# A fused transformer block in float32: the roots of the slot stage spread from a repeated column, its updates taken in halves, and the up products of the leading expert pair set behind its gate products

## The chip, the cores and the metric

One core of a Trainium2 chip runs the whole program in one launch. TensorE (PE) multiplies; its weight loads are listed apart as PEld. VectorE (DVE), ScalarE (ACT) and GpSimd (POOL) do the elementwise work, and SyncE's queue (SP) issues the DMAs. Every engine works through its own list of instructions strictly in order and waits on semaphores. The metric is the device time of one execution in microseconds (us); less is better.

## The reference

Four residual steps on x (2 x 256 tokens of 128 values), with a context of 2 x 512 tokens: cross attention with 16 heads and rotary keys; an expert layer with 16 experts, each of which chooses its 64 tokens, and a shared expert; three rounds of slot attention in which the tokens are the slots; and a channel mix. The change touches the second and the third.

```python
topk_score, topk_ids = jax.lax.top_k(scores.T, cap)
xin = h[topk_ids]
up = jnp.einsum('ecd,efd->ecf', xin, up_w) + up_b[:, None, :]
g = jnp.einsum('ecd,efd->ecf', xin, gw) + gb[:, None, :]
eo = jax.nn.silu(g) * up
...
for _ in range(NUM_ITERS):
    sn = rmsnorm(slots, slot_norm_w)
    q_proj = sn @ Wq.T
    scores = jnp.einsum('bkd,bmd->bkm', q_proj, k_proj) * SCALE
    attn = jax.nn.softmax(scores, axis=-2)
    attn = attn / (jnp.sum(attn, axis=-1, keepdims=True) + EPS)
    updates = jnp.einsum('bkm,bmd->bkd', attn, v_proj)
    slots = gru_cell(updates, slots, gru_wih, gru_whh, gru_bih, gru_bhh)
```

## The kernel before

All orders are written by hand: each engine has one block of code whose calls stand in the order in which the engine runs them, and each step adds one to a semaphore. In the slot stage a semaphore counts the steps of one engine for one batch entry b (0 or 1), and `at(steps, step, it)` gives the count to wait for; so the lists `PE_STEPS`, `ACT_STEPS` and `DVE_STEPS` must name the steps in the order of the code.

**The leading expert pair.** Experts go in pairs j = 0 to 7, 64 rows each, in the two halves of a tile of 128 rows. The chosen tokens are gathered by products with 0/1 matrices: `one_hots(c)` (L1063) writes `onehot` on DVE for the three groups c of experts (0 to 3, 4 to 7, 8 to 15), four tiles each, and `take(c)` on PE multiplies them into `xinT`. For a pair, `expert_in(j, 0)` is its gate products (`bS<-wexp,xinT`), `expert_in(j, 1)` its up products. DVE adds the biases (`gbuf` L1098, `ubuf` L1106), ACT takes the tanh (`tbuf` L704), DVE makes `abuf` (L1103) and `hbuf` (L1110), and PE turns `hbuf` (`turn_hidden`, `bT<-ident,hbuf`, L1537). Before, DVE writes all twelve tiles of `onehot` ahead of the first `gbuf`, and PE runs, for pair 0: gate products, `take(1)`, `chosen_biases`, `spread_slots`, up products, `row_logits`, then the gate products of pair 1.

**An iteration of the slot stage** (`pe.Fori(0, ITERS)`, L1665), for both b, with the work of b = 1 between that of b = 0. The slots lie transposed as `sT` (128 values x 256 slots).

1. ACT squares them (`sq` L660), PE takes the means (`mean_square`, `bS<-mean_col,sq`), DVE adds epsilon (`ms` L1130), POOL raises to the power -1/2 (`rr` L529): two columns of 128 roots.
2. `hidden` on PE: the three products of the recurrent cell on the old slots (`bK<-sT,small` and `bR<-sT,small` for b = 0, `bV` and `bT` for b = 1).
3. The roots are needed along the free axis, in every row. Before, DVE multiplies the identity by them (`spread` on DVE, `dg` L1136: 128 x 256), and PE multiplies a matrix of ones by `dg` (`spread` on PE, `bS<-dg,ones`). DVE then forms the normalised slots (`sn` L1142).
4. `slot_scores` on PE: four products, one for each tile m of 128 keys (`bS<-sn,k1T`); DVE takes the extreme of each row for a half h of two tiles (`largest`, `nmx` L1148), ACT the exponentials with their sums (`exp_slots`, `e` L742, each followed by a read of the accumulator).
5. `share` on DVE: the reciprocal of two sums (`rden` L1155) and the values scaled by it (`vs` L1157), for one half h.
6. `updates` on PE (`bS<-vs,e`): for each of the two tiles k of 128 slots, the sum over the four m. Before, a call does one k over all m; the first call waits for both halves of `vs` in turn.
7. `totals` on DVE (`de` L1165, `rd` L1168), ACT scales (`utok` L750), PE turns it (`turn_updates`, L1655), ACT copies (`updT` L755), and `gates` on PE adds the cell's other products. ACT takes the gates (`tr` L760, `tz` L763), DVE `rh`, `npre`, `keep`, ACT the candidate (`ncan` L768), DVE `part` and the new `sT` (L1191). `half` (L773, slots halved) and `hnb` (L775, a copy of a recurrent product) are needed only there.

PE is in order: what it waits for in step 3 or 6 of one b holds up everything behind it of both.

Of the kernel before, what the change touches and what calls it, by code (L numbers as in the profile page):

```python
# [44 lines left out]
for _n, _c in _W:  # L45
# [10 lines left out]
            ("mean", "spread", "hidden", "scores0", "scores1", "updates", "turned", "reset", "gates"))  # L56
ACT_STEPS = ("square", "half", "hn", "e0", "e1", "e2", "e3", "u0", "u1", "updT", "r", "z", "n")
DVE_STEPS = ("slots", "ms", "dg", "sn", "mx0", "mx1", "rden0", "vs0", "rden1", "vs1", "de2", "rd2", "rh", "npre", "keep",
# [15 lines left out]
def flamingo_kernel(nc, x_in, ctx_in, vec_in, wkq_in, wv_in, rope_in, wo_in, small_in, bo_in, downb_in,  # L74
                    wexp_in, bexp_in, out):
    stack = ExitStack()
    with stack:
# [133 lines left out]
        dg = [sb(f"dg{b}", 2 * P) for b in range(B)]  # L211
# [324 lines left out]
        def _(act):  # L536
# [220 lines left out]
            def gates_out(b, it):  # L757

                act.wait_ge(slot_pe[b], at(PE_STEPS[b], "reset", it))
                nc.scalar.activation(tr[b][:, :], rB[b][:, 0:S], ACT.Tanh, scale=0.5,  # L760
                                     bias=hbias[:, 0:1]).then_inc(slot_act[b], 1)
                act.wait_ge(slot_pe[b], at(PE_STEPS[b], "gates", it))
                nc.scalar.activation(tz[b][:, :], zB[b][:, 0:S], ACT.Tanh, scale=0.5,  # L763
                                     bias=hbias[:, 1:2]).then_inc(slot_act[b], 1)
# [5 lines left out]

            def hidden_out(b, it):

                nc.scalar.activation(half[b][:, :], sT[b][:, :], ACT.Copy, scale=0.5).then_inc(slot_act[b], 1)  # L773
# [4 lines left out]
            def act_slots(it, last=False):  # L778
                square(1, it)
                for b in range(B):  # L780
                    hidden_out(b, it)
                    exp_slots(b, 0, it)
                    exp_slots(b, 1, it)
                update_out(0, it)
                turned_out(0, it)
                update_out(1, it)
                gates_out(0, it)
                turned_out(1, it)
                candidate(0, it)
                gates_out(1, it)  # L790
# [22 lines left out]
        def _(dve):  # L813
# [249 lines left out]
            def one_hots(c):  # L1063
                lo, hi, _ = takes[c]
                for t in range(TT):
# [5 lines left out]
            for c in range(len(takes)):  # L1071
                one_hots(c)
# [22 lines left out]
            for j in range(EP):  # L1095
# [3 lines left out]
                if j:  # L1099
                    token_rows(j - 1)  # L1100

# [50 lines left out]
            def share(b, h, it):  # L1152

                dve.wait_ge(slot_act[b], at(ACT_STEPS, f"e{2 * h + 1}", it))
                v.reciprocal(rden[b][:, 2 * h:2 * h + 2], den[b][:, 2 * h:2 * h + 2]).then_inc(slot_dve[b], 1)  # L1155
                dve.wait_ge(slot_dve[b], at(DVE_STEPS, f"rden{h}", it))
# [13 lines left out]
            def reset(b, it):  # L1170
                dve.wait_ge(slot_act[b], at(ACT_STEPS, "r", it))
# [3 lines left out]
                dve.wait_ge(slot_act[b], at(ACT_STEPS, "z", it))  # L1175
# [3 lines left out]
            def kept(b, it):  # L1179

                dve.wait_ge(slot_act[b], at(ACT_STEPS, "z", it))
# [3 lines left out]
            def renew(b, it):  # L1185

                dve.wait_ge(slot_act[b], at(ACT_STEPS, "n", it))
# [6 lines left out]
            def dve_slots(it, last=False):  # L1194
                spread(0, it)
                normal_slots(0, it)
                rms(1, it)
                spread(1, it)
# [3 lines left out]
                share(0, 0, it)  # L1202
                share(0, 1, it)
                largest(1, 0, it)
                largest(1, 1, it)
                share(1, 0, it)
                totals(0, it)
                share(1, 1, it)
                totals(1, it)
# [41 lines left out]
        def _(pe):  # L1251
# [324 lines left out]
            for j in range(EP):  # L1576
                if j:
                    turn_hidden(j - 1)
                if j == 0:
                    take(1)  # L1580
# [7 lines left out]
                expert_in(j, 1)  # L1588
# [25 lines left out]
            def mean_square(b, it):  # L1614
                pe.wait_ge(slot_act[b], at(ACT_STEPS, "square", it))
# [16 lines left out]
            def slot_scores(b, it):  # L1632
                pe.wait_ge(slot_dve[b], at(DVE_STEPS, "sn", it))
                for h in range(2):
                    for m in (2 * h, 2 * h + 1):
                        a = b * M + m * P
                        last = mm(work1[b][:, m * S:(m + 1) * S], k1T[:, a:a + P], sn[b][:, :])
                    last.then_inc(slot_pe[b], 1)

            def updates(b, k, it):  # L1640

                for m in range(MT):
                    if k == 0 and m % 2 == 0:

                        pe.wait_ge(slot_dve[b], at(DVE_STEPS, f"vs{m // 2}", it))
                    last = mm(work1[b][:, k * (D + 1):(k + 1) * (D + 1)],
                              e1[b][:, m * S + k * P:m * S + (k + 1) * P],
                              vs[b][:, m * (D + 1):(m + 1) * (D + 1)], m == 0, m == MT - 1)
                if k:
                    last.then_inc(slot_pe[b], 1)  # L1650

            def turn_updates(b, it):
                for k in range(2):
                    pe.wait_ge(slot_act[b], at(ACT_STEPS, f"u{k}", it))
# [102 lines left out]
```

## Time and profile before

| | us |
|---|---|
| median of 3 runs | 259.44 (259.14 to 261.15) |
| the profiled execution's own time | 261.42 |
| its span, first to last instruction | 259.4 |
| PE busy (share of the span) | 230.7 (89%) |
| DVE busy | 191.5 (74%) |
| ACT busy | 122.3 (47%) |
| POOL busy | 32.7 (13%) |
| mean granted clock of PE | 0.987 of full speed |

Busy time counts an instruction from its start to its end. Matmuls overlap: a float32 product is two passes, listed as two MATMULs, and the next pass starts long before the end of the last; so a PE that looks busy for the length of a group may have been held up inside it. Times in the rows are in us from the start of the span. The chain of waits goes back from the last instruction and gives, for each stretch, the work that everything behind it stood in line for. In square brackets a row has the idle time of its engine just before it and what ended it.

### The profile page before, as it was taken

The numbers are of one execution on the slowest core, as the hardware profiler recorded it, in microseconds if no ns is written. First come the engines' busy times: TensorE is split into PE (matmuls) and PEld (weight loads), VectorE is DVE, ScalarE is ACT, GpSimd is POOL, SyncE is SP. The second block draws the span as 40 slices with busy tenths as digits, with TensorE's granted clock in tenths as the row PEclk, the third lists the DMA queues.
The fourth block names the chain that finished last, engine by engine and source line by source line (L and its number), as shares of the span: only waits on it lengthen the run. The fifth ranks groups of instructions, "written<-read, shape, count | busy, mean of one in ns | idle before, by whom it ended". The sixth has DMA issues, their size and how long they took to land.

```text
span 259.4 us, 6201 instructions
## 1 busy us (share of the span) xinstructions
PE 230.7 (89%) x2344; PEld 172.0 (66%) x2344; DVE 191.5 (74%) x442; ACT 122.3 (47%) x258; POOL 32.7 (13%) x50
## 2 busy tenths in 40 slices
PE   6589999989999999999789999998789889789874
PEld 2268778877888988988334455555469668678633
DVE  2888879859998998705699878999456467457594
ACT  2353584655756656704521133342335647546613
POOL 3574300000000000002470000000120020030020
PEclk9779999999999999999999999999999999999999
DMA  5903576999742323102999709100000000000001
GB/s 155 377 6 95 208 262 173 306 257 323 217 156 103 122 82 126 45 3 63 335 320 326 255 0 299 27 0 3 1 0 4 0 0 0 0 1 0 0 0 40
DMA packets 10626, 30.42 MB, mean 117 GB/s; under 512 B 1632, under 2 KB 2416, under 8 KB 10480
## 3 DMA queue, kind: packets, MB, share of 16 engines
q1 hardware_dynamic: 10608, 30.18, 36.0%
q8 instruction: 11, 0.18, 0.3%
q14 instruction: 7, 0.06, 0.1%
HBM read 21.46 MB, written 0.26 MB: 84 GB/s over the span
## 4 chain that ended last, share of the span: by engine, by line
PE 58%; DVE 21%; ACT 7%; DMA 6%; issue 4%; POOL 1%; SPq 1%; POOLq 0%; DVEq 0%; ACTq 0%
PE bS L1253 28%; PE bV L1253 13%; PE bK L1253 6%; PE bR L1253 6%; DMA swapT<-prod 4%; DVE work L1048 2%; DVE top L1046 2%; ACT e L742 2%; PE bT L1537 2%; DMA x_t<-in_x 2%; DVE nmx L1148 1%; PE bT L1253 1%; PE bT L1366 1%; DVE vs L1157 1%; DVE prod L886 1%
## 5 line engine op out<-in xcount | busy, mean ns | idle before, releaser
L588 ACT ACTIVATE ex<-bS 128x1024 f32<-128x1024 f32 x32 | 31.8, 1019 | 10.6 <-PE bS L1253 10.6
L1253 PE MATMUL bV<-vals,ex 128*64 128x65 f32 x960 | 31.3, 223 | 1.2 <-DMA vals<-v_sb 1.2
L1253 PEld LDWEIGHTS bV<-vals,ex 128*64 128x64 f32 x960 | 29.2, 138 | 3.7 <-DMA vals<-v_sb 1.4
L920 DVE TENSOR_SCALAR ex<-ex 128x1024 f32<-128x1024 f32 x32 | 22.2, 695 | 3.6 <-ACT ex L588 3.3
L1253 PE MATMUL bS<-q_hi,k_hi 64*128 64x256 f32 x128 | 20.2, 307 | 1.0 <-ACT ex L588 0.5
L1253 PE MATMUL bS<-q_hi,k_lo 64*128 64x256 f32 x128 | 18.4, 278 | 0.0
L1253 PE MATMUL bS<-q_lo,k_hi 64*128 64x256 f32 x128 | 18.4, 278 | 0.0
L1253 PE MATMUL bS<-wexp,xinT 128*64 128x512 f32 x64 | 16.9, 607 | 0.6 <-ACT xinT L693 0.6
L742 ACT ACTIVATE e<-bS,nmx 128x256 f32<-128x256 f32 x24 | 11.1, 471 | 11.5 <-DVE nmx L1148 11.5
L566 ACT ACTIVATE k_hi<-prod 128x512 fp32r<-128x512 f32 x16 | 10.0, 628 | 13.1 <-DVE prod L893 13.1
L1253 PEld LDWEIGHTS bS<-q_hi,k_hi 64*128 64x128 f32 x128 | 12.4, 185 | 4.5 <-issue 3.6
L498 POOL TENSOR_TENSOR xr<-xve,mhalf 128x2 f32<-128x2 f32 x6 | 4.3, 710 | 85.4 <-DVE xve L1010 85.4
L1253 PE MATMUL bT<-ones,ident 128*128 128x512 f32 (+1 forms) x24 | 13.1, 671 | 1.9 <-POOL ones L444 1.8
L1253 PE MATMUL bS<-vs,e 128*128 128x129 f32 x96 | 13.3, 281 | 1.6 <-DVE vs L1157 1.6
L893 DVE TENSOR_TENSOR prod<-prod,swapT 128x512 f32<-128x512 f32 x16 | 10.9, 684 | 4.1 <-DMA swapT<-prod 4.1
L1253 PEld LDWEIGHTS bS<-vs,e 128*128 128x128 f32 x96 | 11.9, 191 | 2.9 <-DVE vs L1157 2.8
L1253 PEld LDWEIGHTS bS<-q_hi,k_lo 64*128 64x128 f32 x128 | 12.5, 187 | 0.0
L1253 PEld LDWEIGHTS bS<-q_lo,k_hi 64*128 64x128 f32 x128 | 12.5, 186 | 0.0
L1253 PE MATMUL bS<-sn,k1T 128*128 128x256 f32 x48 | 11.7, 386 | 0.5 <-DVE sn L1142 0.5
L607 ACT ACTIVATE oT<-bT 128x256 f32 (+1 forms) x16 | 6.1, 381 | 11.6 <-PE bT L1366 11.5
L704 ACT ACTIVATE tbuf<-gbuf 128x512 f32<-128x512 f32 x8 | 5.1, 632 | 13.2 <-DVE gbuf L1098 13.2
L886 DVE TENSOR_TENSOR prod<-bK,rope 128x1024 f32<-128x1024 f32 x8 | 9.8, 1224 | 0.8 <-POOL k_lo L470 0.2
(310 smaller groups left out, 537.9 us busy)
## 6 DMA issues: line engine op xcount, KB each, us to landing
wexp<-in_wexp SPq DMA_DIRECT2D x16, 768.0 KB, 6.9
vals<-v_sb SPq DMA_DIRECT2D x16, 260.0 KB, 3.5
swapT<-prod SPq DMA_DIRECT2D x32, 128.0 KB, 2.1
wexp<-in_bexp SPq DMA_DIRECT2D x16, 256.0 KB, 9.0
small<-in_small SPq DMA_DIRECT2D x1, 1160.0 KB, 5.4
wkq<-in_wkq SPq DMA_DIRECT2D x1, 896.0 KB, 8.5
ctx_t<-in_ctx SPq DMA_DIRECT2D x2, 256.0 KB, 4.5
wv<-in_wv SPq DMA_DIRECT2D x1, 512.0 KB, 5.6
```

The lines of the kernel that those rows point to most:

```text
L566: nc.scalar.activation(k_hi[b][:, :], ksum[b], ACT.Copy).then_inc(k_h, 1)
L588: nc.scalar.activation(ex[b][:, d * 4 * S:(d + 1) * 4 * S], bS[d][:, :], ACT.Exp, scale=ATT_SCALE).then_inc(exp_s, 1)
L607: nc.scalar.activation(oT[:, bass.ds(p * T + b * S, S)], bT[:, 0:S], ACT.Copy).then_inc(oT_s, 1)
L704: nc.scalar.activation(tbuf[:, :], gbuf[:, :], ACT.Tanh, scale=0.5).then_inc(th_s, 1)
L742: nc.scalar.activation(e1[b][:, m * S:(m + 1) * S], work1[b][:, m * S:(m + 1) * S], ACT.Exp, scale=-1.0, bias=nmx[b][:, m:m + 1], accum_ou ...
L886: v.tensor_tensor(out=prod[b][:, :].rearrange("p (n m) -> p n m", n=2), in0=kbank[b][:, :].unsqueeze(1).broadcast_to([P, 2, M]), in1=rope[ ...
L893: v.tensor_tensor(out=ksum[b], in0=ksum[b], in1=swapT[b][:, :], op=ALU.add).then_inc(k_sum, 1)
L920: v.tensor_scalar(out=part, in0=part, scalar1=EXP_HI, scalar2=EXP_LO, op0=ALU.min, op1=ALU.max).then_inc(clip_s, 1)
L1046: v.max(out=top8[:, :], in_=src[:, :]).then_inc(pick_s, 1)
L1048: v.match_replace(out=work[:, :], in_to_replace=top8[:, :], in_values=src[:, :], imm_value=-1.0)\
L1253: return nc.tensor.matmul(o, a, b, start=start, stop=stop)
L1537: last = nc.tensor.transpose(bT[:, f * P:(f + 1) * P], hbuf[:, f * P:(f + 1) * P], ident[:, :])
```

## The change

1. **Roots by a repeated column.** `dg` and the DVE step `spread` are gone. PE takes each column of `rr`, repeated 128 times, as the stationary operand against the identity: two products of 128 columns in place of one of 256. PE now waits for POOL.
2. **Updates in halves.** A call of `updates` does one half h of the tiles m, for both k. `share` is split into `share` (the reciprocal) and `scale_values`.
3. **Orders.** On PE the scores go half by half, `spread(1)` stands behind the first half of b = 0, and `hidden(1)` moves from ahead of the scores of b = 1 to behind the updates of b = 0. On DVE `largest(1, 0)` moves ahead of `share(0, 1)`. On ACT `half` and `hnb` move behind exponentials, `hnb` of b = 1 to behind `updT` of b = 0.
4. **The leading pair.** Its up products stand right behind its gate products, ahead of `take(1)`. DVE writes the last two tiles of `onehot` later: one behind `gbuf`, one behind `hbuf`.

```diff
+            def halve(b, it):
+                act.wait_ge(slot_dve[b], at(DVE_STEPS, "slots", it))
+                nc.scalar.activation(half[b][:, :], sT[b][:, :], ACT.Copy, scale=0.5).then_inc(slot_act[b], 1)
...
             def act_slots(it, last=False):
                 square(1, it)
-                for b in range(B):
-                    hidden_out(b, it)
-                    exp_slots(b, 0, it)
-                    exp_slots(b, 1, it)
+                exp_slots(0, 0, it)
+                hidden_out(0, it)
+                exp_slots(0, 1, it)
+                halve(1, it)
+                exp_slots(1, 0, it)
+                exp_slots(1, 1, it)
+                halve(0, it)
                 update_out(0, it)
                 turned_out(0, it)
+                hidden_out(1, it)
                 update_out(1, it)
...
-            for c in range(len(takes)):
-                one_hots(c)
+            one_hots(0)
+            one_hots(1)
+            one_hots(2, 0, 2)
...
                 if j:
                     token_rows(j - 1)
+                else:
+                    one_hots(2, 2, 3)
...
+                if j == 0:
+                    one_hots(2, 3)
...
-            def spread(b, it):
-
-                dve.wait_ge(slot_pool[b], at(POOL_STEPS, "rstd", it))
-                v.tensor_tensor(out=dg[b][:, :].rearrange("p (k j) -> p k j", k=2),
-                                in0=ident[:, :].unsqueeze(1).broadcast_to([P, 2, P]), in1=bc(rr[b][:, :], P),
-                                op=ALU.mult).then_inc(slot_dve[b], 1)
...
                 if j == 0:
+                    expert_in(j, 1)
                     take(1)
                     chosen_biases()
...
-                expert_in(j, 1)
+                if j:
+                    expert_in(j, 1)
...
             def spread(b, it):
-                pe.wait_ge(slot_dve[b], at(DVE_STEPS, "dg", it))
-                mm(work1[b][:, 0:S], ones[:, :], dg[b][:, :]).then_inc(slot_pe[b], 1)
+                pe.wait_ge(slot_pool[b], at(POOL_STEPS, "rstd", it))
+                for k in range(2):
+                    last = mm(work1[b][:, k * P:(k + 1) * P], rr[b][:, k:k + 1].broadcast_to([P, P]), ident[:, :])
+                last.then_inc(slot_pe[b], 1)
...
+            def updates(b, h, it):
+
+                pe.wait_ge(slot_dve[b], at(DVE_STEPS, f"vs{h}", it))
+                for k in range(2):
                     for m in (2 * h, 2 * h + 1):
...
```

The first place is PE in an iteration of the slot stage, from the first scores of b = 0 on. `slot_dve0` is the semaphore of DVE's steps for b = 0, `slot_pool1` that of POOL's for b = 1; `bS0`, `sn0`, `vs0` belong to b = 0, and `e10` is the exponentials of b = 0, `e11` those of b = 1. Before:

```order
L1253 MATMUL bS0<-sn0,k1T 128x256 [waits slot_dve0]
L1253 MATMUL bS0<-sn0,k1T 128x256 x3
L1253 MATMUL bS1<-dg1,ones 128x256 [waits slot_dve1]
L1253 MATMUL bV<-sT1,small 128x256 [waits v1_s,slot_dve1]
L1253 MATMUL bV<-sT1,small 128x256
L1253 MATMUL bT<-sT1,small 128x256
L1253 MATMUL bS1<-sn1,k1T 128x256 [waits slot_dve1]
L1253 MATMUL bS1<-sn1,k1T 128x256 x3
```

And now:

```order
L1264 MATMUL bS0<-sn0,k1T 128x256 [waits slot_dve0]
L1264 MATMUL bS0<-sn0,k1T 128x256
L1264 MATMUL bS1<-ident,rr1 128x128 [waits slot_pool1]
L1264 MATMUL bS1<-ident,rr1 128x128
L1264 MATMUL bS0<-sn0,k1T 128x256 [waits slot_dve0]
L1264 MATMUL bS0<-sn0,k1T 128x256
L1264 MATMUL bS1<-sn1,k1T 128x256 [waits slot_dve1]
```

The spread of b = 1 moved up by two products and waits for POOL, and the three products of `hidden(1)` are no longer in this stretch.

The second place is PE in the same iteration, at the updates (a REGISTER_ALU row works out a count to wait for). Before:

```order
L1253 MATMUL bS0<-vs0,e10 128x129 [waits slot_dve0]
L1253 MATMUL bS0<-vs0,e10 128x129
L1645 REGISTER_ALU
L1253 MATMUL bS0<-vs0,e10 128x129 [waits slot_dve0]
L1253 MATMUL bS0<-vs0,e10 128x129 x5
L1253 MATMUL bS1<-vs1,e11 128x129 [waits slot_dve1]
L1253 MATMUL bS1<-vs1,e11 128x129
L1253 MATMUL bS1<-vs1,e11 128x129 [waits slot_dve1]
L1253 MATMUL bS1<-vs1,e11 128x129
```

And now:

```order
L1264 MATMUL bS0<-vs0,e10 128x129 [waits slot_dve0]
L1264 MATMUL bS0<-vs0,e10 128x129 x3
L1656 REGISTER_ALU
L1264 MATMUL bS0<-vs0,e10 128x129 [waits slot_dve0]
L1264 MATMUL bS0<-vs0,e10 128x129 x3
L1264 MATMUL bV<-sT1,small 128x256 [waits v1_s,slot_dve1]
L1264 MATMUL bV<-sT1,small 128x256
L1264 MATMUL bT<-sT1,small 128x256
L1264 MATMUL bS1<-vs1,e11 128x129 [waits slot_dve1]
L1264 MATMUL bS1<-vs1,e11 128x129 x3
```

`hidden(1)` now stands between the updates of the two b, and each wait for a half of `vs` has four products behind it.

The third place is DVE at the leading pair. Before:

```order
L1067 TENSOR_TENSOR onehot<-iota1,slotT 128x256 x7
L1067 TENSOR_TENSOR onehot<-iota1,slotT 128x512 x4
L1098 TENSOR_TENSOR gbuf<-bS0,wexp 128x512 [waits gu_ps,w_ready]
L1103 SCALAR_TENSOR_TENSOR abuf<-tbuf,gbuf 128x512 [waits th_s]
L1106 TENSOR_TENSOR ubuf<-bS0,wexp 128x512 [waits gu_ps]
L1110 TENSOR_TENSOR hbuf<-abuf,ubuf 128x512 [waits ub_s,am_s]
```

And now:

```order
L1076 TENSOR_TENSOR onehot<-iota1,slotT 128x256 x7
L1076 TENSOR_TENSOR onehot<-iota1,slotT 128x512 x2
L1108 TENSOR_TENSOR gbuf<-bS0,wexp 128x512 [waits gu_ps,w_ready]
L1076 TENSOR_TENSOR onehot<-iota1,slotT 128x512
L1115 SCALAR_TENSOR_TENSOR abuf<-tbuf,gbuf 128x512 [waits th_s]
L1118 TENSOR_TENSOR ubuf<-bS0,wexp 128x512 [waits gu_ps]
L1122 TENSOR_TENSOR hbuf<-abuf,ubuf 128x512 [waits ub_s,am_s]
L1076 TENSOR_TENSOR onehot<-iota1,slotT 128x512
```

Two of the wide tiles moved from ahead of `gbuf` to behind it and behind `hbuf`.

## Rows read from the trace of the kernel before

**Rows 1.** Busy time by stage: stretch, length, busy us (instructions) of PE, PEld, DVE, ACT, POOL.

```profile
144.00:151.00 7.00, 6.13 (x34) 2.76 (x35) 6.02 (x13) 1.30 (x4) 0.00 (x0) 1.00 0.53 159
209.02:227.35 18.33, 15.89 (x88) 13.30 (x88) 11.09 (x33) 10.57 (x34) 1.54 (x2) 1.00 0.00 0
```

**Rows 2.** The chain of waits through the leading pair: start, length, engine and work.

```profile
148.07 1.03 PE bS L1253 x4
149.13 0.70 DVE ubuf L1106
149.92 0.70 DVE hbuf L1110
```

**Rows 3.** Instructions in order of time at the leading pair: start, length, engine, line, work.

```profile
141.81 5.18 DVE L1067 TENSOR_TENSOR onehot<-iota,slotT 128x256 fp32r<-128x256 f32 x12
...
144.37 1.08 PE L1253 MATMUL bS<-wexp,xinT 128*64 128x512 f32 x4 [0.56 <-ACT xinT L693]
...
146.91 0.69 DVE L1098 TENSOR_TENSOR gbuf<-bS,wexp 128x512 f32<-128x512 f32 x1
...
148.29 0.69 DVE L1103 SCALAR_TENSOR_TENSOR abuf<-tbuf,gbuf 128x512 f32<-128x512 f32 x1 [0.70 <-ACT tbuf L704]
...
149.11 1.06 PE L1253 MATMUL bS<-wexp,xinT 128*64 128x512 f32 x4
...
150.67 0.66 PE L1537 MATMUL bT<-ident,hbuf 128*128 128x128 f32 x4 [0.50 <-DVE hbuf L1110]
```

**Rows 4.** Instructions in order of time, second iteration, from the means to the scores.

```profile
209.02 0.61 PE L1253 MATMUL bS<-mean_col,sq 128*128 128x1 f32 x4 [0.87 <-ACT sq L660]
...
209.91 0.84 POOL L529 TENSOR_TENSOR rr<-ms,mhalf 128x2 f32<-128x2 f32 x1 [14.96 <-DVE ms L1130]
...
210.44 0.59 PE L1253 MATMUL bR<-sT,small 128*128 128x256 f32 x2
...
210.78 0.42 DVE L1136 TENSOR_TENSOR dg<-ident,rr 128x256 f32<-128x256 f32 x1
...
211.26 0.70 PE L1253 MATMUL bS<-dg,ones 128*128 128x256 f32 x2 [0.23 <-DVE dg L1136]
...
212.00 0.42 DVE L1142 TENSOR_TENSOR sn<-bS,sT 128x256 f32<-128x256 f32 x1 [0.79 <-PE bS L1253]
212.34 0.16 DVE L1130 TENSOR_SCALAR ms<-bS 128x2 f32<-128x2 f32 x1
...
212.47 1.99 PE L1253 MATMUL bS<-sn,k1T 128*128 128x256 f32 x8 [0.18 <-DVE sn L1142]
212.57 0.70 POOL L529 TENSOR_TENSOR rr<-ms,mhalf 128x2 f32<-128x2 f32 x1 [1.83 <-DVE ms L1130]
```

**Rows 5.** The same view, second iteration, from the updates to the next means.

```profile
217.76 1.95 PE L1253 MATMUL bS<-vs,e 128*128 128x129 f32 x16
...
220.05 0.71 PE L1253 MATMUL bS<-vs,e 128*128 128x129 f32 x4 [0.34 <-DVE vs L1157]
...
220.96 0.71 PE L1253 MATMUL bS<-vs,e 128*128 128x129 f32 x4 [0.20 <-DVE vs L1157]
...
222.82 0.16 DVE L1165 TENSOR_SCALAR de<-bS 128x2 f32<-128x2 f32 x1 [1.92 <-PE bS L1253]
...
227.35 0.61 PE L1253 MATMUL bS<-mean_col,sq 128*128 128x1 f32 x4 [0.87 <-ACT sq L660]
```

**Rows 6.** The instructions on the tile onehot: ns of one, least/median/most.

```profile
L1067 DVE TENSOR_TENSOR onehot<-iota,slotT x12: 418/421/687, 141.8 to 146.3; 128x256 fp32r<-128x256 f32 x8, 128x512 fp32r<-128x512 f32 x4
```

**Rows 7.** The instructions on the tile rr: ns of one, least/median/most.

```profile
L529 POOL TENSOR_TENSOR rr<-ms,mhalf x6: 697/699/841, 191.7 to 230.9; 128x2 f32<-128x2 f32 x6
```

**Rows 8.** The chain of waits, second iteration, from the second extremes of b = 0 to its `vs`.

```profile
215.28 0.69 DVE nmx L1148
...
217.25 0.43 DVE vs L1157
```

**Rows 9.** Weight loads by form: busy us, mean ns of one, idle before.

```profile
L1253 PEld LDWEIGHTS bS<-vs,e 128*128 128x128 f32 x96 | 11.9, 191 | 2.9 <-DVE vs L1157 2.8
```

More of the change, by code:

```diff
@@ L55 @@
 PE_STEPS = (("mean", "hidden", "spread", "scores0", "scores1", "updates", "turned", "reset", "gates"),
-            ("mean", "spread", "hidden", "scores0", "scores1", "updates", "turned", "reset", "gates"))
-ACT_STEPS = ("square", "half", "hn", "e0", "e1", "e2", "e3", "u0", "u1", "updT", "r", "z", "n")
-DVE_STEPS = ("slots", "ms", "dg", "sn", "mx0", "mx1", "rden0", "vs0", "rden1", "vs1", "de2", "rd2", "rh", "npre", "keep",
+            ("mean", "spread", "scores0", "scores1", "hidden", "updates", "turned", "reset", "gates"))
+ACT_STEPS = (("square", "e0", "e1", "hn", "e2", "e3", "half", "u0", "u1", "updT", "r", "z", "n"),
+             ("square", "half", "e0", "e1", "e2", "e3", "hn", "u0", "u1", "updT", "r", "z", "n"))
+DVE_STEPS = ("slots", "ms", "sn", "mx0", "mx1", "rden0", "vs0", "rden1", "vs1", "de2", "rd2", "rh", "npre", "keep",
              "part")
@@ L210, in flamingo_kernel @@
         rr = [sb(f"rr{b}", 2) for b in range(B)]
-        dg = [sb(f"dg{b}", 2 * P) for b in range(B)]
         sn = [sb(f"sn{b}", S) for b in range(B)]
@@ L1062, in _, with one_hots @@
             dve.wait_ge(par_s, PAR_IOTA)
-            def one_hots(c):
+            def one_hots(c, first=0, end=TT):
                 lo, hi, _ = takes[c]
-                for t in range(TT):
+                for t in range(first, end):
                     a = t * E * CAP
@@ L1202, in dve_slots @@
                 share(0, 0, it)
+                scale_values(0, 0, it)
+                largest(1, 0, it)
                 share(0, 1, it)
-                largest(1, 0, it)
+                scale_values(0, 1, it)
                 largest(1, 1, it)
                 share(1, 0, it)
+                scale_values(1, 0, it)
                 totals(0, it)
                 share(1, 1, it)
+                scale_values(1, 1, it)
                 totals(1, it)
@@ L1628, in spread, with slot_scores @@
             def spread(b, it):
-                pe.wait_ge(slot_dve[b], at(DVE_STEPS, "dg", it))
-                mm(work1[b][:, 0:S], ones[:, :], dg[b][:, :]).then_inc(slot_pe[b], 1)
-            def slot_scores(b, it):
-                pe.wait_ge(slot_dve[b], at(DVE_STEPS, "sn", it))
-                for h in range(2):
-                    for m in (2 * h, 2 * h + 1):
[L1636 to L1649, printed above, removed]
+                pe.wait_ge(slot_pool[b], at(POOL_STEPS, "rstd", it))
+                for k in range(2):
+                    last = mm(work1[b][:, k * P:(k + 1) * P], rr[b][:, k:k + 1].broadcast_to([P, P]), ident[:, :])
+                last.then_inc(slot_pe[b], 1)
+            def slot_scores(b, h, it):
+                pe.wait_ge(slot_dve[b], at(DVE_STEPS, "sn", it))
+                for m in (2 * h, 2 * h + 1):
+                    a = b * M + m * P
+                    last = mm(work1[b][:, m * S:(m + 1) * S], k1T[:, a:a + P], sn[b][:, :])
+                last.then_inc(slot_pe[b], 1)
+            def updates(b, h, it):
+                pe.wait_ge(slot_dve[b], at(DVE_STEPS, f"vs{h}", it))
+                for k in range(2):
+                    for m in (2 * h, 2 * h + 1):
+                        last = mm(work1[b][:, k * (D + 1):(k + 1) * (D + 1)],
+                                  e1[b][:, m * S + k * P:m * S + (k + 1) * P],
+                                  vs[b][:, m * (D + 1):(m + 1) * (D + 1)], m == 0 and k == 0, m == MT - 1 and k == 1)
+                if h:
                     last.then_inc(slot_pe[b], 1)
@@ L1669, in _ @@
                 mean_square(1, it)
-                slot_scores(0, it)
+                slot_scores(0, 0, it)
                 spread(1, it)
-                hidden(1, it)
-                slot_scores(1, it)
+                slot_scores(0, 1, it)
+                slot_scores(1, 0, it)
+                slot_scores(1, 1, it)
                 updates(0, 0, it)
                 updates(0, 1, it)
+                hidden(1, it)
                 updates(1, 0, it)
```

29 lines of the change are left out of this document (15 added, 14 removed).

## The prediction

> **What bounds the kernel now.** I read the busy time by stage first [rows 1]. In the second iteration of the slot stage PE is busy for 15.89 of 18.33 us, DVE for 11.09, ACT for 10.57. So PE is what three such iterations are made of, and what can be won in one is its lost time: 2.44 us that show as idle, and what is lost inside groups. At the leading pair PE is busy for 6.13 of 7.00.
>
> Then the chain of waits at the leading pair [rows 2]: it leaves PE at the up products, goes through `ubuf` and `hbuf` on DVE and comes back to PE at the turn of `hbuf`. The order of time says why [rows 3]: the gate products of pair 0 end at 145.45 (144.37 + 1.08), but `gbuf` starts at 146.91, since DVE is still at its twelve `onehot` tiles; and PE, done with the gate products of pair 1 at 150.17, idles 0.50 for `hbuf`.
>
> Last the order of time in an iteration. It falls in three: from the means to the scores, 209.02 to 212.47, 3.45 us [rows 4]; from there to `de` of b = 1, 212.47 to 222.82, 10.35; and from `de` to the next means, 222.82 to 227.35, 4.53 [rows 5]; together 18.33. In the first part PE stands still for `dg`, in the second twice for `vs` of b = 1.
>
> **How long a pass takes.** Eight passes of 256 columns took 1.99, two took 0.70, both behind a wait [rows 4]: six more cost 1.29, 0.215 each. Two that waited for nothing took 0.59 [rows 4]; so a first load behind a wait costs 0.11, and a pass is done 0.375 (0.59 - 0.215) after its start. For 129 columns, sixteen in a stream took 1.95 and four behind a wait 0.71 [rows 5]; without the 0.11 the four are 0.60, so a pass costs (1.95 - 0.60)/12 = 0.1125.
>
> **The change part by part.**
>
> *Roots.* `rr` of b = 0 ends at 210.75, `dg` runs from 210.78 to 211.20, and the spread starts at 211.26, its first pass 0.11 later at 211.37 [rows 4]. Now PE waits for `rr` itself: 210.75 + 0.06 (as from `dg` to PE) + 0.11 = 210.92. The products of `hidden` ahead of it let PE go at 210.44 + 2 x 0.215 = 210.87, so they are no longer a cover and not yet the limit. The spread is four passes of 128 columns, 0.60 as above, for two of 256, 0.59. Gain: 0.45. The power takes 0.70 at least [rows 7], which I put for the first iteration: `dg` came 0.14 sooner there and now `hidden` is the limit, so some 0.35. The trace has no load of a repeated column; the nearest row is any load of 128 x 128, 0.191 [rows 9], and I take that. It can't be bounded well from above; if it were three times that, see the last rival.
>
> The Trainium skill (TensorE: Matmul & The Clock Gate, Part 3, The mechanism) says of the weight load that it "overlaps with in-flight MATMULs only when row_grp differs". These loads fill all rows, and a spread now has four in place of two. Sixteen passes went out 0.1125 apart, each with a load of 0.191 of its own [rows 5, 9], so here they overlap and the trace does not agree. By the rule a spread would cost 2 x 0.191 more and six of them 2.3 us; it is kept as a rival.
>
> *Second spread.* PE now waits for `rr` of b = 1 between the halves of b = 0's scores, and the rest of these and all scores of b = 1 stand behind it. `ms` follows 0.34 after the start of `sn`, `rr` ends 0.93 after the start of `ms` (213.27 - 212.34) [rows 4]: at PE at 0.34 + 0.93 + 0.06 + 0.11 = 1.44 from the start of `sn`. PE is done with the first half at 0.47 + 0.11 + 4 x 0.215 = 1.44. A tie; with the longer power 0.14. I take 0.05.
>
> *Updates.* In a stream the eight passes behind the first sixteen would have gone out by 217.76 + 24 x 0.1125 = 220.46; they went out by 220.96 + 0.11 + 0.45 = 221.52 [rows 5]. So the two waits for `vs` of b = 1 cost 1.06, more than the 0.34 and 0.20 in brackets, since each also empties the pipe. Now `hidden(1)`, six passes of 0.215 = 1.29, stands ahead of these updates, and its work is taken from ahead of the scores of b = 1: PE does the same passes, and what it did early it does where it waited. Both waits go. `vs` of b = 1 is then early by about 1 us for either half.
>
> *The wait that comes.* The second half of b = 0's updates now needs `vs` sooner. From the start of the second `nmx` to the end of that `vs` it is 2.40 (217.68 - 215.28) [rows 8]; with 0.04 from PE to DVE, 0.06 back and 0.11 for the load it is there 2.61 after the last score pass of b = 0 has ended. PE has four score products of b = 1, 8 x 0.215 = 1.72, and the first half of the updates, 8 x 0.1125 = 0.90, less the 0.16 by which the last pass outlives its slot: 2.46. So PE waits 0.15. The first half's `vs` is due some 0.15 before it is needed.
>
> *At nothing.* `nmx` of (1, 0) goes ahead of `rden` of (0, 1) on DVE; it lies in the time in which ACT does the two exponentials that `rden` waits for. If it doesn't, its 0.60 falls on PE: the first rival. On ACT `hnb` and the two `half` lie in idle time, as ACT has 7.8 us of it in an iteration [rows 1]; `hnb` of b = 1 waits for products that now end over 1 us before ACT comes to it. If `half` ahead of `utok` were in the way, it would cost its 0.3. From `de` to the next means nothing is moved: 4.53 stays. No DMA is moved, and the up products wait for no weights that the gate products don't wait for.
>
> An iteration: 0.45 + 1.06 - 0.15 - 0.05 = 1.31; the first 1.2; three 3.8.
>
> *The leading pair.* The twelve tiles took 146.91 - 141.81 = 5.10 [rows 3]; their lengths as listed are 8 x 0.421 + 4 x 0.687 = 6.12 [rows 6], so each overlaps the next by 0.085, and a wide one holds DVE for 0.60. `gbuf` goes 1.20 earlier, to 145.71, just behind its products. `abuf` follows at 147.09, with one wide tile in between (146.31 to 147.0). The up products, behind the gate products, end near 146.5, so `ubuf` no longer waits, `hbuf` ends at 149.2. PE has moved work and no more of it, and comes to the turn at 150.1. It no longer waits: the 0.50 idle and 0.1 for the first load, 0.6. The last wide tile goes behind `hbuf` and is done by 149.9, before `take(2)` behind the turn. Bounds: 0 if the tiles hold up something behind them, 0.7 if the pipe refill is larger.
>
> **Sum.** 3.8 + 0.6 = 4.4 us. The profiled execution took 261.42 (span 259.4 and 2.0 around it) and would take 257.0. It is 2.0 above the median of the runs, 259.44; I put the gain on the median: **255.0 us**.
>
> **The rivals.**
>
> - *The wait for `vs` moves rather than goes.* `nmx` of (1, 0) pushes `rden` and `vs` of (0, 1) back by its 0.60, PE waits that long in front of the second half of b = 0, three times. For it: DVE is in order and the product that this `nmx` waits for comes just ahead. Against: the exponentials take longer than it. 4.4 - 1.8 = 2.6: 256.8.
> - *The leading pair gives nothing*, as the late `onehot` tiles hold up `take(2)` or `row_scores`. For it: both now stand behind `hbuf` on DVE. Against: PE comes to `take(2)` after 150.5. 255.6.
> - *Loads stand in line* (the rule above): 4.4 - 2.3 = 2.1: 257.3. Against: the stream of sixteen.
> - *Nothing moves*: the halves need what they needed before and another engine's string, ACT's exponentials above all, sets the iteration. ACT's 10.57 of 18.33 is against it. 259.4.
> - *Slower: the load of a repeated column.* If reading one column 128 times takes three times a load's 0.191, and the passes can't run on meanwhile, 24 loads cost 24 x 0.38 = 9.1 more, 4.7 net: 264.1. It decides from 4.4/24 = 0.18 a load, twice the usual. For it: no row has such a load. Against: all loads of 128 columns in the trace are much alike.
>
> **How the numbers follow.** Forecast 0.74; the rivals in order 0.08, 0.07, 0.04, 0.04, 0.03. The forecast's own range: 254.3 with neither new wait and 0.7 at the pair, 255.9 with both doubled and half of the rest; the runs before spread by -0.3 and +1.7 about their median, which a new median can take over in part. With the first three rivals I give 253.9 to 257.5; outside lie mainly the last two. About 1%, 2.6 us, is what a measurement of this kernel can tell from no change. Faster by over 1%: the forecast and the second rival, and part of the first, 0.82; within 1%: 0.15; slower by over 1%: 0.03.
>
> **What would show it.** Right: from means to means 17.0 us in the second iteration (18.33 less 1.31); the products on `rr` starting about 0.1 after `rr` ends; groups of `vs,e` of b = 1 with no idle before them; an idle of 0.15 or less before the second half of b = 0; the turn of the first `hbuf` at 150.1 with no idle. Wrong: products on `rr` longer than 0.71 or their loads above 0.2; an idle of 0.5 or more before the updates of b = 0; an iteration above 17.6.

## The result, and the profile after

The changed kernel takes 255.98 us (median of 5 runs, 255.04 to 257.28) beside 259.49 for the kernel before (5 runs, 259.14 to 261.15): a ratio of 0.9855, 95% interval 0.9809 to 0.9901. The forecast was 255.0 with a range of 253.9 to 257.5. The profiled execution took 255.98 (span 253.8, mean granted clock 0.991). Some runs come out over 1.5% above the fastest of the same kernel, a slow state: three of the 23 runs behind the median 261.08 below and one of the 12 of the first experiment were such and are left out.

Busy time by stage, the columns as in [rows 1]:

```profile
142.90:149.90 7.00, 6.67 (x37) 3.35 (x38) 6.54 (x14) 1.41 (x5) 0.00 (x0) 1.00 0.62 188
...
206.15:223.12 16.97, 15.31 (x93) 13.21 (x93) 10.36 (x31) 10.38 (x34) 1.53 (x2) 1.00 0.00 0
```

The second iteration is 16.97 in place of 18.33. Both stretches ran at a granted clock of 1.00, before as after, so the clock has no part in the difference of these two. At the leading pair PE is busy for 6.67 of the 7.00 in place of 6.13.

The leading pair in order of time (start, length, engine, line, work, in brackets the idle time ahead), to be read beside [rows 3]. Before, the first tile `xinT` of the chosen tokens:

```profile
143.84 0.38 ACT L693 ACTIVATE xinT<-bR 128x256 f32<-128x256 f32 x1 [5.50 <-PE bR L1253]
...
190.83 0.61 PE L1253 MATMUL bS<-mean_col,sq 128*128 128x1 f32 x4 [0.28 <-ACT sq L660]
```

And now:

```profile
140.67 3.97 DVE L1076 TENSOR_TENSOR onehot<-iota,slotT 128x256 fp32r<-128x256 f32 x10
...
142.70 0.38 ACT L693 ACTIVATE xinT<-bR 128x256 f32<-128x256 f32 x1 [5.52 <-PE bR L1264]
...
143.23 1.94 PE L1264 MATMUL bS<-wexp,xinT 128*64 128x512 f32 x8 [0.56 <-ACT xinT L693]
...
144.57 0.68 DVE L1108 TENSOR_TENSOR gbuf<-bS,wexp 128x512 f32<-128x512 f32 x1
145.17 0.68 DVE L1076 TENSOR_TENSOR onehot<-iota,slotT 128x512 fp32r<-128x512 f32 x1
...
147.34 0.69 DVE L1122 TENSOR_TENSOR hbuf<-abuf,ubuf 128x512 f32<-128x512 f32 x1
...
148.95 0.66 PE L1548 MATMUL bT<-ident,hbuf 128*128 128x128 f32 x4
...
189.11 0.61 PE L1264 MATMUL bS<-mean_col,sq 128*128 128x1 f32 x4 [0.28 <-ACT sq L660]
```

The gate and up products of the pair, eight MATMULs, now run as one group, `gbuf` starts 1.34 after the group and no longer 2.54, and the turn has no bracket: `hbuf` ends at 148.03, 0.92 ahead of it. This execution came to the pair earlier for a reason of its own. Its `xinT` starts at 142.70, before it was 143.84; these 1.14 arise ahead of every instruction that the change touches. So stretches are compared below, not points in time: from this `xinT` to the first means of the slot stage it was 190.83 - 143.84 = 46.99, and is 189.11 - 142.70 = 46.41. The pair gives 0.58.

The second iteration from the means to the scores, beside [rows 4]:

```profile
206.15 0.61 PE L1264 MATMUL bS<-mean_col,sq 128*128 128x1 f32 x4 [0.87 <-ACT sq L660]
...
207.03 0.84 POOL L529 TENSOR_TENSOR rr<-ms,mhalf 128x2 f32<-128x2 f32 x1 [14.05 <-DVE ms L1144]
...
207.99 0.64 PE L1264 MATMUL bS<-ident,rr 128*128 128x128 f32 x4
...
209.15 1.13 PE L1264 MATMUL bS<-sn,k1T 128*128 128x256 f32 x4 [0.17 <-DVE sn L1149]
209.25 0.69 POOL L529 TENSOR_TENSOR rr<-ms,mhalf 128x2 f32<-128x2 f32 x1 [1.38 <-DVE ms L1144]
210.12 0.61 PE L1264 MATMUL bS<-ident,rr 128*128 128x128 f32 x4
...
210.56 2.83 PE L1264 MATMUL bS<-sn,k1T 128*128 128x256 f32 x12
...
211.39 1.59 PEld L1264 LDWEIGHTS bS<-sn,k1T 128*128 128x128 f32 x8 [0.21 <-DVE sn L1149]
```

`rr` ends at 207.87 and its products start 0.12 later. From means to scores it is 3.00 for 3.45. The second spread follows the first half of the scores without a bracket. Behind it a small wait is new: in a stream, 0.216 apart, the next twelve passes would take 2.75, and they take 2.83. The 0.08 are lost where the weight loads of b = 1 wait for its `sn`; before, `hidden(1)` stood there. A loss this small leaves no bracket on PE. The rest of the iteration, beside [rows 5]:

```profile
213.22 2.02 PE L1264 MATMUL bS<-vs,e 128*128 128x129 f32 x16
...
215.09 1.03 PE L1264 MATMUL bV<-sT,small 128*128 128x256 f32 x4
...
216.38 1.05 PE L1264 MATMUL bS<-vs,e 128*128 128x129 f32 x8
217.27 0.38 PE L1668 MATMUL bS<-ident,utok 128*128 128x128 f32 x2
...
217.49 1.06 PE L1264 MATMUL bS<-vs,e 128*128 128x129 f32 x8
...
218.59 0.16 DVE L1174 TENSOR_SCALAR de<-bS 128x2 f32<-128x2 f32 x1 [2.24 <-PE bS L1264]
...
220.68 0.70 PE L1264 MATMUL bV<-updT,small 128*128 128x256 f32 x2 [0.62 <-ACT updT L755]
```

Sixteen passes of b = 0 took 1.95 and take 2.02: the new wait inside is 0.07. The groups of b = 1 have no bracket and the lengths of an undisturbed stream (seven steps of 0.1125 and 0.26 for the last pass are 1.05). From the scores to `de` it is 9.44 for 10.35; from there to the next means 4.53 as before.

By iteration, from means to means, and for the third from its means to the start of the last `sT`, at 246.89 before and now at

```profile
223.12 0.61 PE L1264 MATMUL bS<-mean_col,sq 128*128 128x1 f32 x4 [0.87 <-ACT sq L660]
...
241.28 0.42 DVE L1200 SCALAR_TENSOR_TENSOR sT<-part,keep 128x256 f32<-128x256 f32 x1
```

(before 246.89 - 227.35 = 19.54, after 18.16): the gains are 1.15, 1.36 and 1.38. With the pair it is 4.47. The other 1.14 of the 5.6 between the spans is the early start.

### The profile page after: what moved, and what is told of

It reads as the page before. It is cut to its first block, busy times and chain, and to the rows that moved or that the text cites. A ratio compares the mean times of both kernels' runs of the same rounds, so it can differ in the third digit from the quotient of the medians.

```text
span 253.8 us, 6219 instructions
## 1 busy us (share of the span) xinstructions
PE 228.7 (90%) x2356; PEld 171.5 (68%) x2356; DVE 188.9 (74%) x436; ACT 121.6 (48%) x258; POOL 32.9 (13%) x50
## 4 chain that ended last, share of the span: by engine, by line
PE 70%; DVE 15%; ACT 5%; DMA 4%; issue 3%; POOL 1%; SPq 1%; POOLq 0%; DVEq 0%; ACTq 0%
PE bS L1264 34%; PE bV L1264 16%; PE bK L1264 7%; PE bR L1264 6%; DMA swapT<-prod 2%; DVE work L1057 2%; DVE top L1055 2%; PE bT L1264 2%; PE bT L1548 2%; DMA x_t<-in_x 2%; PE bT L1377 2%; POOL xr L498 1%; DVE xst L828 1%; ACT utok L750 1%; ACT tz L764 1%
## 5 line engine op out<-in xcount | busy, mean ns | idle before, releaser
L588 ACT ACTIVATE ex<-bS 128x1024 f32<-128x1024 f32 x32 | 31.8, 1019 | 10.9 <-PE bS L1264 10.9
L1264 PE MATMUL bS<-vs,e 128*128 128x129 f32 x96 | 12.4, 277 | 0.0
L1155 DVE TENSOR_REDUCE nmx<-bS 128x2 f32<-128x512 f32 x12 | 8.2, 687 | 4.3 <-PE bS L1264 4.3
```

The source lines that it names most:

```text
L588: nc.scalar.activation(ex[b][:, d * 4 * S:(d + 1) * 4 * S], bS[d][:, :], ACT.Exp, scale=ATT_SCALE).then_inc(exp_s, 1)
L1155: v.tensor_reduce(out=nmx[b][:, 2 * h:2 * h + 2], in_=work1[b][:, h * 512:(h + 1) * 512].rearrange("p (m k) -> p m k", k=S), axis=AX.X, op ...
L1264: return nc.tensor.matmul(o, a, b, start=start, stop=stop)
```

## The experiments

Times are medians of 6 to 12 runs, beside runs of the kernel before on the same chip. That kernel's medians on the three chips used were 261.08 (20 runs), 261.2 (11) and 260.68 (17). Runs of one kernel on one chip lie 1.4 to 4 us apart, so sizes below a microsecond are read in the traces: "the iteration" is the second one from means to means, exact to some 0.01 between two executions of the same code: 18.34 in the first experiment for 18.33, 16.96 and 16.97 in the second and fourth for 16.97.

### The fourth part alone

```diff
 # on the kernel before
+                    expert_in(j, 1)
                     take(1)
...
-            for c in range(len(takes)):
-                one_hots(c)
+            one_hots(0)
+            one_hots(1)
+            one_hots(2, 0, 2)
```

> The kernel before with the fourth part of the change alone (up products of the leading pair behind its gate products, the last two onehot tiles later). If the prediction's terms hold: 0.6 us faster than the kernel before (259.5 to 258.9), the idle of 0.50 ahead of the turn of the first hbuf gone, gbuf of pair 0 about 1.2 earlier. If the late tiles hold up take(2) or row_scores (the second rival): no gain, the turn no longer idle but an idle of about 0.5 at take(2).

261.12 beside 261.08, ratio 0.9998 (0.9957 to 1.0039): 0.6 can't be told from none in this way. The trace can tell it. Its rows at the pair:

```profile
141.76 0.38 ACT L693 ACTIVATE xinT<-bR 128x256 f32<-128x256 f32 x1 [5.50 <-PE bR L1258]
...
148.02 0.66 PE L1542 MATMUL bT<-ident,hbuf 128*128 128x128 f32 x4
```

From `xinT` to the turn it was 150.67 - 143.84 = 6.83, here 6.26, and to the first means 46.43 for 46.99: 0.56 won and kept. The iteration is 18.34. The late tiles hold up nothing.

### The slot stage alone

```diff
 # on the changed kernel
-                    expert_in(j, 1)
                     take(1)
...
-                if j:
-                    expert_in(j, 1)
+                expert_in(j, 1)
```

(with the twelve tiles of `onehot` back ahead of the first `gbuf`)

> The changed kernel without its fourth part, so the slot stage alone (roots, halves, orders). If the prediction's terms hold: 3.8 us faster than the kernel before (259.5 to 255.7), about 17.0 from means to means in the second iteration. If the 3.5 between the medians of before and after is the true size of the change, the slot stage gives some 2.9 and the iteration is 17.3 or more.

257.34, 3.74 below the median beside it, ratio 0.9871 (0.9813 to 0.9929). The iteration is 16.96, the first one 17.04, and the turn of `hbuf` waits again:

```profile
148.82 0.65 PE L1543 MATMUL bT<-ident,hbuf 128*128 128x128 f32 x4 [0.50 <-DVE hbuf L1119]
```

The slot stage gives 3.9 (1.15, 1.37 and 1.37) for 3.8 by the terms. With the 0.56 of the pair alone that is 4.45 for the 4.47 of both, so the slot stage and the pair don't touch each other.

### The roots alone

```diff
 # on the kernel before
-                pe.wait_ge(slot_dve[b], at(DVE_STEPS, "dg", it))
-                mm(work1[b][:, 0:S], ones[:, :], dg[b][:, :]).then_inc(slot_pe[b], 1)
+                pe.wait_ge(slot_pool[b], at(POOL_STEPS, "rstd", it))
+                for k in range(2):
+                    last = mm(work1[b][:, k * P:(k + 1) * P], rr[b][:, k:k + 1].broadcast_to([P, P]), ident[:, :])
+                last.then_inc(slot_pe[b], 1)
```

(with `dg` and its step on DVE gone)

> The kernel before with the roots by a repeated column alone (dg and its step gone, PE waits for POOL; orders and updates as before). If the prediction's term holds: 0.45 in the second and third iteration and about 0.35 in the first, 1.25 together (259.5 to 258.2), 17.9 from means to means in the second, the two idles for vs of b = 1 unchanged. If the gain of the slot stage needs its parts together, because the time won before the scores is lost again at vs: 0, 18.3. If the loads of a repeated column cost more than other loads: slower.

260.13, 0.95 below the median beside it, ratio 0.9966 (0.9932 to 1.0), which hardly tells it from none. The iterations are 17.96, 17.89 and 19.11: gains of 0.23, 0.44 and 0.43, 1.10 in all. The two waits for `vs` of b = 1 stand as they stood:

```profile
217.77 0.71 PE L1243 MATMUL bS<-vs,e 128*128 128x129 f32 x4 [0.34 <-DVE vs L1149]
...
218.68 0.71 PE L1243 MATMUL bS<-vs,e 128*128 128x129 f32 x4 [0.20 <-DVE vs L1149]
```

So time won ahead of the scores is not lost again at `vs`: everything behind them, the exponentials and `vs` too, comes earlier by the same amount.

### The changed kernel once more

> The changed kernel itself once more, beside the kernel before on the same chip. If the gain is what the trace shows from the first changed instruction on (0.59 at the pair and 3.88 in three iterations): 4.4 to 4.5 us (259.5 to 255.1). If the difference of the medians is the size and the trace's the accident: 3.5 (256.0).

256.78, 4.30 below the median beside it, ratio 0.9841 (0.9787 to 0.9894): 2.8 to 5.6 us, so the runs allow 3.5 as well as 4.5. The trace decides: the iterations are 17.04, 16.97 and 18.18, from `xinT` to the means it is 46.42, 4.44 in all for the 4.47 of the first profile. The 3.5 between the first two medians came from five runs each of kernels whose runs lie 2 us and more apart. The traces show where much of that arises: the start of this `xinT`, ahead of everything changed, lies between 141.37 and 143.84 in the thirteen profiled executions of this study, and most of the 2.5 is there before the first exponentials of the cross attention (`ex`), which start between 30.1 and 32.6. It goes with the granted clock of PE in the first 30 us, on average 1.00 of full speed in three executions (`ex` from 30.1 to 30.6), 0.94 in seven (30.8 to 31.8) and 0.89 in three (31.9 to 32.6; the kernel before is one of these, the changed kernel has 0.94 in the first profile and 0.89 in this one). That the clock is the cause was not tried.

### Updates in the old form

```diff
 # on the changed kernel: updates(b, k, it) as it stood before
+                for m in range(MT):
+                    if k == 0 and m % 2 == 0:
+                        pe.wait_ge(slot_dve[b], at(DVE_STEPS, f"vs{m // 2}", it))
```

> The changed kernel with the updates in their old form (a call does one k over all four m, the first call waits for both halves of vs in turn); all orders as changed. If the halves do part of the work against the waits for vs: the second four passes of a b want the second half of vs 0.45 sooner, for both b, so some 0.4 an iteration is lost, 1.3 in all (16.97 becomes 17.4), with idles ahead of groups of vs,e. If the moved hidden(1) alone does it and the halves are only another way of writing: 0, 16.97.

257.02 (261.2 beside it), ratio 0.987 (0.982 to 0.992). The iterations are 17.48, 17.42 and 18.61: 0.45 lost in each, 1.34. All of it lies at one place, the second four passes of b = 0:

```profile
212.34 0.61 PE L1264 MATMUL bS<-vs,e 128*128 128x129 f32 x4
213.21 1.61 PE L1264 MATMUL bS<-vs,e 128*128 128x129 f32 x12 [0.26 <-DVE vs L1166]
```

In a stream the second group would have come 4 x 0.1125 = 0.45 after the first; it came 0.87 after. The bracket shows 0.26 of these 0.42; the other 0.16 are the time by which the last pass of the first group outlives its step. Behind the wait the first load costs another 0.11 (the twelve passes take 1.61; in a stream 11 x 0.1125 + 0.26 = 1.50). That is 0.53, less the 0.07 that the changed kernel loses there: 0.46 for the 0.45 measured. In b = 1 nothing waits: `hidden(1)` covers that. The expectation had idles at both b.

### The products of `hidden(1)` back between the scores

```diff
 # on the changed kernel
                 slot_scores(0, 1, it)
+                hidden(1, it)
                 slot_scores(1, 0, it)
...
-                hidden(1, it)
                 updates(1, 0, it)
```

> The changed kernel with hidden(1) back between the two b's scores on PE, where it stood before; halves, roots and the other orders as changed. If hidden(1) is what fills the wait for vs of b = 1: the wait comes back in part, 0.25 to 0.3 an iteration (16.97 becomes 17.25), 0.8 in all, and the wait of 0.07 for the second half of b = 0 goes, as six passes of 0.215 then stand ahead of it. If the halves alone remove the waits: 0 or slightly faster.

256.01, ratio 0.9822 (0.9774 to 0.987). By the medians it would be as good as the change (256.78 on another chip); the trace shows 17.26, 17.18 and 18.39, so 0.22, 0.21 and 0.23 lost. And the place is another than expected:

```profile
214.75 2.96 PE L1264 MATMUL bS<-vs,e 128*128 128x129 f32 x24
217.59 0.59 PE L1668 MATMUL bS<-ident,utok 128*128 128x128 f32 x2
...
218.01 1.06 PE L1264 MATMUL bS<-vs,e 128*128 128x129 f32 x8
```

In a stream twenty-four passes would take 23 x 0.1125 + 0.26 = 2.85; they take 2.96, without a bracket. So of the 1.06 for `vs` of b = 1 only 0.11 comes back, ahead of the passes on its first half. What waits longer is the turn behind them, 0.59 for 0.38: PE now comes to it before ACT has written all of `utok` of b = 0 (217.17 + 0.62 = 217.79). From the first of the 24 to the group behind the turn it is 3.26, for 24 x 0.1125 + 0.22 = 2.92 in a stream: 0.34 lost, 0.11 of it for `vs` and 0.23 at the turn. Against that the changed kernel's two small waits go, 0.07 for `vs` of b = 0 and 0.08 for `sn` of b = 1; that leaves some 0.2, as measured. So the moved products are not what the removal of the two waits hangs on: without them the rest of the change removes all but 0.11.

### The extremes of b = 1 back behind `vs` of b = 0

```diff
 # on the changed kernel
-                largest(1, 0, it)
                 share(0, 1, it)
                 scale_values(0, 1, it)
+                largest(1, 0, it)
```

> The changed kernel with nmx of (1, 0) back behind vs of (0, 1) on DVE. If the prediction is right that this nmx lies in the time in which ACT does the exponentials, its late place costs vs of b = 1 and not vs of b = 0: 0.2 an iteration, 0.5 in all slower. If the first rival is right (the early nmx pushes vs of b = 0 back): up to 0.07 an iteration faster, which is all that PE now waits there.

256.18, ratio 0.9841 (0.9791 to 0.989). The iterations are 17.19, 17.13 and 18.33: 0.15 to 0.17 lost in each. Two groups of PE show it:

```profile
212.92 2.02 PE L1264 MATMUL bS<-vs,e 128*128 128x129 f32 x16
...
216.10 1.16 PE L1264 MATMUL bS<-vs,e 128*128 128x129 f32 x8
```

The sixteen passes of b = 0 take 2.02 as with the early `nmx`, so in the changed kernel the first rival's push does not exist; eight of b = 1 take 1.16 for 1.05. In this kernel the early `nmx`, put at nothing, is worth 0.5 in all.

### Both old: updates by k, and `hidden(1)` early

The two edits above together.

> The changed kernel with both at once: updates in their old form and hidden(1) back between the two b's scores. Each alone cost less than the prediction's 1.06 for the two waits (0.45 and 0.22 an iteration), and neither brought back a wait for vs of b = 1. If each of the two edits hides that wait on its own, so that it shows only with both undone: more than the sum, 0.9 to 1.0 an iteration (16.97 becomes 17.9), with idles ahead of two groups of vs,e of b = 1. If they are two separate gains at two places: the sum, 0.67 (17.64), no such idles.

259.13 (260.68 beside it), ratio 0.9943 (0.9916 to 0.9969). The iterations are 17.96, 17.89 and 19.09, for the roots alone 17.96, 17.89 and 19.11: 0.92 to 0.93 lost in each, where the two alone lost 0.45 + 0.21 = 0.66. The lost time is the wait for `vs` again:

```profile
214.11 0.69 DVE L1155 TENSOR_REDUCE nmx<-bS 128x2 f32<-128x512 f32 x1 [0.94 <-PE bS L1264]
...
214.77 2.67 PE L1264 MATMUL bS<-vs,e 128*128 128x129 f32 x20
...
214.90 0.43 DVE L1166 TENSOR_TENSOR vs<-v,rden 128x258 f32<-128x258 f32 x1
...
217.97 0.71 PE L1264 MATMUL bS<-vs,e 128*128 128x129 f32 x4 [0.53 <-DVE vs L1166]
```

In a stream the second group would stand at 214.77 + 20 x 0.1125 = 217.02; it stands at 217.97, and its first load costs another 0.11: 1.06 lost, as much as the prediction read for the two waits before. Less the changed kernel's two small waits of 0.07 and 0.08 that is 0.91 for the 0.92 measured. So either part alone covers the wait for `vs` of b = 1 (the halves all but 0.11 of it), and each leaves a smaller one elsewhere: without the halves PE waits in b = 0, without the moved products at the turn.

The expectation had idles ahead of two groups of b = 1; only its second half waits. The twenty passes lose 0.27 inside (19 x 0.1125 + 0.26 = 2.40 in a stream), without a bracket on PE: the fifth is due at 214.77 + 0.45 = 215.22 and needs the second half of `vs` of b = 0, which ends at 214.90 + 0.43 = 215.33. This is the push of the first rival. With `hidden(1)` early, DVE stands 0.94 at the early `nmx` for the scores of b = 1, and `rden` and `vs` of (0, 1) stand behind it. So here the early `nmx` takes the wait for the first half of b = 1 away and wins nothing by it: the iterations are those of the roots alone, where the `nmx` is late.

### `hidden(1)` split

PE still idles 0.62 for `updT` and 0.87 for the squares in each iteration. Two of the three products of `hidden(1)` go into the first of these.

```diff
 # on the changed kernel: hidden is its first product alone
+            def hidden_gates(b):
+                mm(rB[b][:, 0:S], w("hh", 0), sT[b][:, :], True, False)
+                mm(zB[b][:, 0:S], w("hh", 1), sT[b][:, :], True, False)
...
                 turn_updates(1, it)
+                hidden_gates(1)
                 gates(1, it)
```

> The changed kernel with hidden(1) split on PE: its first product stays behind the updates of b = 0, its other two go behind the turn of the updates of b = 1, where PE idles for updT. If the iteration is bound by PE's lost time, 0.62 for updT and 0.87 for the squares, then four passes of 0.215 = 0.86 taken from a busy place and put in that idle give 0.6 to 0.7 an iteration (16.97 becomes 16.3), about 2 us in all, 254. If those passes were still needed where they stood to cover the wait for vs of b = 1, the wait comes back there: 0 or slower.

254.03 (261.2 beside it), ratio 0.9754 (0.97 to 0.9809). The iterations are 16.27, 16.21 and 17.40: 0.76 to 0.77 less than the changed kernel in each, where 0.6 to 0.7 was expected. The idle is filled:

```profile
215.06 0.48 PE L1670 MATMUL bS<-ident,utok 128*128 128x128 f32 x2
...
217.78 0.60 PE L1264 MATMUL bV<-sT,small 128*128 128x256 f32 x2
218.22 0.59 PE L1264 MATMUL bT<-sT,small 128*128 128x256 f32 x2
218.65 0.62 PE L1264 MATMUL bV<-updT,small 128*128 128x256 f32 x2
```

One product is cover enough for `vs` of b = 1. The turn of b = 0 takes 0.48, so 0.10 of the 0.86 is lost there.

### `half` of b = 0 out of the way, with and without the split

```diff
 # on the split kernel, and on the changed kernel
-                halve(0, it)
                 update_out(0, it)
                 turned_out(0, it)
+                halve(0, it)
```

> The split hidden(1) of the run before (16.21 an iteration) with half of b = 0 on ACT behind updT of b = 0 in place of ahead of utok of b = 0. In the split kernel PE's turn of the updates of b = 0 took 0.48 for 0.38, so it waited for utok. If half is what utok stands behind: 0.1 to 0.15 an iteration faster, 16.1, and the turn 0.38. If utok waits for rd instead: 16.21.

> The changed kernel with half of b = 0 on ACT behind updT of b = 0, as in the run beside it, but hidden(1) not split. The prediction put half ahead of utok at nothing, or at 0.3 if it is in the way. If hidden(1) ahead of the turn covers utok: 0, 16.97. If not: 0.1 to 0.3 an iteration faster.

With the split: 253.95 (260.68 beside it), ratio 0.9747 (0.9706 to 0.9787); the iterations are 16.18, 16.11 and 17.31, 0.09 to 0.10 less than the split alone. The turn:

```profile
215.66 0.38 PE L1670 MATMUL bS<-ident,utok 128*128 128x128 f32 x2
```

Without it: 256.49, ratio 0.9848 (0.9806 to 0.989), the iterations 17.03, 16.97 and 18.17: nothing. So `half` does delay `utok`, but in the changed kernel the three products of `hidden(1)` cover that. The kernel with both edits is the fastest of all here by the traces (its median and that of the split alone, 253.95 and 254.03, are not told apart): 0.86 an iteration, 2.6 us in three, ahead of the changed kernel.

## Why the prediction came out as it did

- *The leading pair*, 0.6: measured 0.58 in the changed kernel, 0.57 in its second profile, 0.56 alone. The turn stood 0.50 in wait and now doesn't; 148.95 is 150.09 in the old kernel's time (1.14 later), for a forecast of 150.1. The second rival (late tiles hold something up) is out.
- *The roots*, 0.45 an iteration and 0.35 in the first: 0.44, 0.43 and 0.23. The first iteration's term was too large. There `hidden` is the limit, as said, and all that goes is 0.15 of start and 0.09 of length (0.70 to 0.61).
- *The load of a repeated column*, taken as any load. Weight loads by form in the changed kernel (busy us, mean ns of one):

```profile
L1264 PEld LDWEIGHTS bS<-vs,e 128*128 128x128 f32 x96 | 12.1, 191 | 0.3
...
L1264 PEld LDWEIGHTS bS<-ident,rr 128*128 128x128 f32 x24 | 3.2, 189 | 0.8 <-POOL rr L529 0.3
```

  189 ns for 191: the slower rival falls. Four passes with four such loads take 0.61, as the forecast's 0.60, so the loads lie beside the passes and the third rival falls too. That rival came from the Trainium skill (TensorE: Matmul & The Clock Gate, Part 3, The mechanism), by which a load and running products overlap only where their groups of rows differ. These loads fill all rows and overlap all the same, so the traces do not agree.
- *The second spread*, 0.05: no idle in front of it, nothing lost. What the step left out lies one place further: the scores of b = 1 now wait 0.08 for `sn`, which `hidden(1)` used to cover.
- *The two waits for `vs` of b = 1*, 1.06: both went, and less the two small waits of 0.07 and 0.08 the halves and orders gave 0.92 an iteration for a forecast of 1.06 - 0.15 - 0.05 = 0.86. But the step that explained it missed. It gave the whole gain to the moved `hidden(1)`, and saw in the halves only a source of the new wait. The halves with the early `nmx` remove the wait as well (`hidden(1)` back: 0.11 of it returns), and the halves are the dearer part to undo: 0.45 lost without them, 0.21 without the move, 0.92 without either. That the sum came out near is in part luck: the change has both covers, and a new wait half as long as forecast was made up by one that was not in the sum.
- *The new wait*, 0.15: 0.07 (2.02 less 1.95).
- *At nothing*: right for `half` of b = 0, which moved away gave nothing. `hnb` and the other `half` were not moved alone; behind `hnb` of b = 1 ACT idles 0.54 for `rd`, so this one holds up nothing:

```profile
217.97 0.47 ACT L778 ACTIVATE hnb<-bV,hbias 128x256 f32<-128x256 f32 x1
...
218.98 0.62 ACT L750 ACTIVATE utok<-bS,rd 128x128 f32<-128x128 f32 x2 [0.54 <-DVE rd L1177]
```

  Wrong for the early `nmx`, which gives 0.15 to 0.17 an iteration: it lies, as said, beside ACT's exponentials and costs nothing, but it also brings `vs` of b = 1 forward, which the step left out. The first rival is out for this change: `nmx` behind `vs` made nothing faster. Its mechanism is real, though, and costs 0.27 where `hidden(1)` stands early and the updates go by k.
- *The sum*, 4.4: the trace gives 4.47, of it 1.10 roots for 1.25 and 2.79 for 2.58 from halves and orders, two small misses against each other. Ahead of `xinT` the two profiles differ by 1.14, behind the start of the last `sT` by nothing (259.4 - 246.89 = 12.51 and 253.8 - 241.28 = 12.52). "Nothing moves" is out.
- *The median*, 255.0: measured 255.98. The miss is not in the terms, as the traces have their sum. The gain was put on a median of three runs, 259.44, and later medians of the same kernel were 260.68 to 261.2; the changed kernel's own later one is 256.78, 4.30 below the 261.08 beside it. What sets the time up to the first `xinT`, 2.5 us apart between executions, goes with the granted clock in the first 30 us; that this is its cause is not shown.

## What to carry to other kernels

In a stream on an in-order engine, ask for each wait what would cover it alone: here two edits covered the same one, and undoing them one at a time showed smaller waits at other places and hardly the one that both had removed. Products whose operands are ready early belong in the idle that no other work can fill; two of the three products of `hidden(1)` were worth more behind the turn (0.76 an iteration) than where they stood. Gains of half a microsecond are read as a stretch between two instructions in the trace, where they repeat to 0.01, and not from medians whose runs lie 1.4 to 4 us apart. A stretch also has to be set against the length that its passes take in a stream: losses of 0.07 to 0.27 stood inside groups without a bracket.

## What the runs showed of the hardware

- A column of 128 values, repeated 128 times by its address pattern, loads as stationary operand in 189 ns, as a plain 128 x 128 tile does.
- A wait inside a stream of products costs more than the idle that the trace shows: at a bracket of 0.26 the next group came 0.42 late and its first load cost 0.11 more. Losses of 0.07, 0.08, 0.11 and 0.27 had no bracket on PE at all.
- POOL's power on 128 x 2 took 0.84 for b = 0 in the second and third iterations and 0.69 to 0.70 in the first and for the other b, before and after the change alike; what lengthens it was not tried.
